# Exact scatter counts in attention's opening, and output steps ahead of the next sum in the shared stage

## The diff under test

In SyncE's `step` the second and third loads of `xa` are issued at the start of the units 1 and 3 and no longer at their end. Before it loads into `xst`, SyncE waits in the first units for the count of the very scatter that read this half (8 and 16) where it waited for one or two batches more (16 and 20). In GpSimd's `pair` of the shared stage the two steps `o` and `ob` of the pair before stand ahead of this pair's sum `sx`, and no longer behind it.

```diff
--- before.py
+++ after.py
@@ -395,21 +395,21 @@
 
             def step(i, w):
                 m, b = w % 2, i * (RING // 2) + w // 2
+                if isinstance(i, int) and i == 0 and w in (1, 3):
+                    sp.wait_ge(xr_ready, 4 if w == 1 else 12)
+                    load_early(w // 2 + 1)
                 if m == 1 and not (isinstance(i, int) and RING * i + w == 1):
                     sp.wait_ge(normed, count(i, w, 1, -1))
                     store_s(b - 1)
                 if m == 0 and exists(i, w, 8):
                     sp.wait_ge(xt_ready, b + 3)
                     if not (isinstance(b, int) and b < 1):
-                        sp.wait_ge(xr_ready, b * 4 + 12)
+                        sp.wait_ge(xr_ready, {1: 8, 2: 16}[b] if isinstance(b, int) and b < 3 else b * 4 + 12)
                     rows(b + 4, w // 2 % 2, xst, xst_in)
                 if exists(i, w, 1):
                     max_rows(i, w + 1)
                 if exists(i, w, AHEAD - 1):
                     pack(i, w + AHEAD - 1)
-                if isinstance(i, int) and i == 0 and w in (1, 3):
-                    sp.wait_ge(xr_ready, 4 if w == 1 else 12)
-                    load_early(w // 2 + 1)
 
             def store_s(b):
                 sp.dma_start(s_d[bass.ds(b * N, N), :].rearrange("(j p) c -> p j c", p=P), sst[:, :, :])\
@@ -624,9 +624,6 @@
                         g.indirect_dma_start(out=rb[:, p, j, :], out_offset=None, in_=ys_d,
                                              in_offset=bass.IndirectOffsetOnAxis(ap=idx3[:, p, j:j + 1], axis=0))\
                          .then_inc(r_in[p], 16)
-                if now:
-                    pool.wait_ge(fin_in[p], h * 48 + 48)
-                    g.tensor_tensor(sx[:, p, :, :], sl[:, p, :, :], nl[:, p, :, :], ALU.add).then_inc(s_added, 1)
                 if last:
                     pool.wait_ge(z_silu, b)
                     pool.wait_ge(s_added, b)
@@ -634,6 +631,9 @@
                     pool.wait_ge(gated, b)
                     wait(pool, o_out[p1], h1 * 16)
                     g.tensor_tensor(ob[:, p1, :, :], o1[:, p1, :, :], xl[:, p1, :, :], ALU.add).then_inc(o_done, 1)
+                if now:
+                    pool.wait_ge(fin_in[p], h * 48 + 48)
+                    g.tensor_tensor(sx[:, p, :, :], sl[:, p, :, :], nl[:, p, :, :], ALU.add).then_inc(s_added, 1)
             pair.engine = pool
             shared_pairs(pair)
```

## The computation

```python
# x: 16 x 256 x 256 fp32; 16 heads of 16; 8 experts, 256 -> 2*512 -> 256
xn = layernorm(x)                                  # no scale, no shift
q, k, v = (xn @ Wq + bq), (xn @ Wk + bk), (xn @ Wv + bv)   # split into heads
att = softmax(q k^T / 4)                           # per batch entry and head
s = att v + xn
# feed-forward, top 1 of 8 experts for each of the 4096 tokens
logits = xn @ router_w.T
e, score = argmax(logits), sigmoid(max(logits))
routed = (up * silu(gate)) @ down_proj[e]          # gate, up = (xn*score) @ gate_up_proj[e]
shared = silu(xn @ shared_gate_w) * (xn @ shared_up_w) @ shared_down_w
out = x + s * silu(shared + routed)
```

## Baseline

| what | value |
|---|---|
| time, median of 3 runs | 759.06 us (753.37 to 762.98) |
| profiled execution: time, span | 751.95 us, 750.4 us |
| TensorE (PE) busy | 667.5 us (89%) |
| VectorE (DVE), ScalarE (ACT), GpSimd (POOL) busy | 437.2, 329.5, 297.1 us |
| TensorE's mean granted clock | 0.929 of full |
| granted clock in 100 to 120, 120 to 140, 140 to 160 us | 1.00, 0.83, 1.00 |
| TensorE's wait for the rows of maxima (`QP<-mm`), 84 to 165 us | 5.5 us, once |
| SyncE issues the second `xa<-xn_d` | at 109.33 us |
| SyncE issues `late<-xn_d` (the line of `rows`), next rows of maxima | at 119.82 us, at 120.29 us |
| TensorE's waits for `x<-xn_d` (the tokens `x2`), 560 to 750 us | 12.8 us in 10 waits |
| GpSimd's waits for `xl<-in_x` ahead of `sx`, 560 to 750 us | 40.8 us in 14 waits |

### Profiler output for the unedited kernel

One profiled execution on the slowest core, in us unless ns is written; L12 is line 12 of the kernel. 1 busy time (PEld: TensorE's weight loads), 2 busy tenths in 40 slices (PEclk: granted clock), 3 DMA queues, 4 the chain that ended last, 5 costly groups with the idle time before them and its releaser, 6 DMA issues.

```text
span 750.4 us, 17259 instructions
## 1 busy us (share of the span) xinstructions
PE 667.5 (89%) x5438; PEld 545.1 (73%) x5439; DVE 437.2 (58%) x933; ACT 329.5 (44%) x693; POOL 297.1 (40%) x330
## 2 busy tenths in 40 slices
PE   0778596999999999998999999999999998888992
PEld 0456474767777767665578888888889998888991
DVE  6765975888888888886034444444444444443431
ACT  1341264767777777766533332233333333332331
POOL 8000055444361727000002566666002565556664
PEclk9775588999999999999589999999999999999997
DMA  8463465777676868541026243441113444553443
GB/s 273 154 175 66 85 172 130 191 155 181 150 187 141 199 151 186 131 120 27 30 81 215 61 133 133 134 140 56 56 49 103 145 129 134 156 167 126 150 131 99
DMA packets 90236, 99.45 MB, mean 133 GB/s; under 512 B 9712, under 2 KB 84336, under 8 KB 90192
## 3 DMA queue, kind: packets, MB, share of 16 engines
q1 hardware_dynamic: 83200, 76.98, 38.9%
q0 software_dynamic: 6992, 21.90, 9.2%
HBM read 50.34 MB, written 22.81 MB: 97 GB/s over the span
## 4 chain that ended last, share of the span: by engine, by line
PE 61%; issue 13%; POOL 10%; DVE 7%; DMA 3%; SPq 3%; ACT 2%; POOLq 0%; DVEq 0%; ACTq 0%
PE ps L1389 22%; PE ps L1230 10%; PE ps L1137 9%; PE ps L1254 7%; PE ps L1184 6%; PE ps L1191 3%; POOL rb L624 3%; POOL o L633 3%; POOL sx L629 2%; SPq L360 2%; DVE mx L967 2%; PE ps L1416 2%; DMA xa<-xn_d 1%; DMA s_d<-sst 1%; PE ps L1153 1%
## 5 line engine op out<-in xcount | busy, mean ns | idle before, releaser
L967 DVE TENSOR_REDUCE mx<-ps 128x2 f32<-128x512 f32 x256 | 164.6, 678 | 38.9 <-PE ps L1206 38.5
L1230 PE MATMUL ps<-QP,KP 50*128 50x256 f32 x512 | 104.5, 324 | 9.7 <-DMA QP<-mm 5.5
L1230 PEld LDWEIGHTS ps<-QP,KP 50*128 50x128 f32 x512 | 74.8, 197 | 43.5 <-issue 14.7
L1206 PE MATMUL ps<-KP,QP 48*128 48x256 f32 x512 | 104.3, 324 | 2.2 <-DVE mx L967 2.0
L1389 PE MATMUL ps<-WHI,xTf 128*128 x312 | 101.8, 408 | 0.6 <-ACT xTf L756 0.6
L1416 PE MATMUL ps<-xT,SHI 128*128 128x256 f32 x512 | 89.2, 287 | 0.9 <-ACT xT L777 0.8
L718 ACT ACTIVATE PT<-ps 128x512 f32<-128x512 f32 x128 | 69.6, 595 | 31.0 <-PE ps L1230 30.8
L718 ACT ACTIVATE late<-ps 128x512 f32<-128x512 f32 x128 | 72.3, 588 | 20.0 <-PE ps L1230 20.0
L534 POOL DMA_DIRECT2D WRAW<-in_wgu x16 | 9.1, 567 | 180.5 <-PE ps L1389 122.7
L1206 PEld LDWEIGHTS ps<-KP,QP 48*128 48x128 f32 x512 | 74.6, 196 | 4.0 <-DVE mx L967 3.2
L1416 PEld LDWEIGHTS ps<-xT,SHI 128*128 128x128 f32 x512 | 74.5, 196 | 1.3 <-issue 1.0
(11 more groups left out here) (164 smaller groups left out, 1324.5 us busy)
## 6 DMA issues: line engine op xcount, KB each, us to landing
QP<-stag SPq DMA_DIRECT2D x96, 128.0 KB, 3.5
KP<-stag SPq DMA_DIRECT2D x96, 128.0 KB, 4.1
WRAW<-in_wgu POOLq DMA_DIRECT2D x16, 512.0 KB, 4.9
xin<-xs_d SPq DMA_DIRECT2D x39, 128.0 KB, 2.1
ys_d<-yb SPq DMA_DIRECT2D x39, 128.0 KB, 1.7
x_all<-in_x SPq DMA_DIRECT2D x4, 1024.0 KB, 9.5
xn_d<-xnr SPq DMA_DIRECT2D x8, 512.0 KB, 2.9
late<-xn_d SPq DMA_DIRECT2D x16, 256.0 KB, 3.4
```

Of the source, the lines that this page charges most:

```text
L967: v.reduce_max(mx[:, w % 2, 2 * hp:2 * hp + 2, j], SA[c % 3], AX.X).then_inc(s_reduced, 1)
L1206: return mmul(SA[c % 3][:, h, :], q[:, col + j * P:col + (j + 1) * P], k[:, col:col + N], start=True, stop=True, tile_position=(HALF * (s ...
L1230: return mmul(ps[:, ST + c % 2, h * N:(h + 1) * N], k[:, col + kt * P:col + (kt + 1) * P], q[:, col:col + N], start=True, stop=True, tile_ ...
```

## A guess before measuring

TensorE was taken to bound both stages, but to wait for transfers hanging on GpSimd through SyncE's queue. Opening 6.5 us plus shared stage 15.5 us gave 22 us from 759, or 737 us, range 728 to 749.

## On the chip

Faster: a run takes 4.5% less time than it did.

The kernel after takes 721.64 us (715.75 to 723.83, four runs), the kernel before, with one more run on the same chip, 756.21 us (751.58 to 762.98): a ratio of 0.955, 95% interval 0.9457 to 0.9643. The profiled executions have spans of 750.4 and 719.9 us, so 30.5 us of the difference can be followed in the traces.

The account below looks back on a forecast made before the run.

Parts of the forecast that it names:

- this mechanism: Shared stage: `ob` frees `xl`, loads are issued, the next `sx` waits 3.13 us, `o` and `ob` run behind it.
- the size of the pair after: Shared stage: a pair falls from 10.68 to 9.5 us, about 1.2 us on each of 13 pairs, 15.5 us.
- come just in time: Shared stage: tokens, asked for after `gz` and two GpSimd steps, arrive just in time for TensorE; pair 9.5 us.
- the reserve in the opening of attention: Attention's opening: 6.5 of 8.84 us lost counted as gain; the remainder put down to GpSimd's own work and other queueing.
- The feared cost: Shared stage: GpSimd stands at `z_silu` before the sum, pair 11.2 us, opening gains nothing, 765 us; chance of slower 0.03.

Follow-up runs that it names:

- the tokens ahead in the queue: Kernel before, with SyncE asking for x2 ahead of its output-step wait and the loads sl, nl, xl; 765.71 us against 755.92, ratio 1.0184.

## Afterwards

### Why the time fell, and why the prediction was too small

**The main cause: the shared stage's loop through GpSimd, 17.9 of 30.5 us.** In the kernel before, a pair's output step `ob` let SyncE issue the next loads, GpSimd then stood at the sum `sx` until `xl` had landed (40.8 us in 14 waits), and only behind that sum did the next output steps run. Each pair paid the latency of a transfer: 10.68 us, against 9.1 us of TensorE's own work. With the output steps ahead of the sum these waits are 1.1 us, the pair takes 9.25 us, and TensorE sets it. With this reordering alone, the kernel took 729.3 us against 755.92 (ratio 0.9725, 95% interval 0.958 to 0.9871), its pair 9.20 us. With the old order and TensorE's tokens asked for a pair earlier, TensorE did its first pairs in 9.09 us each, at full clock throughout, but GpSimd's still took 10.34 us with 38.2 us of waits for `xl`, and the kernel took 749.21 us against 754.81. So the loop was the limit, and TensorE's late tokens and the dips of its clock in that stage were results of it. The prediction had this mechanism right.

**The first step that failed: the size of the pair after.** The prediction put the pair at 9.5 us, as 9.29 us of TensorE's work and some 0.2 us because its tokens would "come just in time". In the kernel after TensorE's transposes are 9.12 us apart where it doesn't wait, its waits for tokens came to 2.9 us in four waits, and the pair to 9.25 us. The first 13 of the 15 steps between the sixteen output steps `ob` took 138.96 us and take 119.95 us: 19.0 us gained where 15.5 were forecast. The last two steps gave 0.7 us, and ahead of the first `ob` 1.8 us were lost, which makes 17.9 us, 2.4 more than forecast. With the reordering alone the stage shortened by 20.0 us.

**The second step that failed: the reserve in the opening of attention, 9.3 us gained for 6.5 forecast.** SyncE's queue sends its transfers in a fixed order, and the rows of maxima for the next unit stood until 120.29 us behind a load that waited for a scatter two further on than its buffer needs. The prediction said so, but it counted only 6.5 of the 8.84 us lost and kept 2.3 us back for GpSimd's own work and other queueing. The traces show the lower clock in that place: TensorE waited 5.5 us for the rows, its grant fell to 0.50 from 122 to 128 us, and that cost about 2.7 us more (an estimate from the grants), so 8.2 us hang on the one wait. The six units now take 50.37 us, the pace of the six behind them (50.67 us). With SyncE's part alone they took 50.87 us; with the exact counts alone, in one execution, 50.97 us; with the early load alone, also in one, 52.01 us. Either half would have done nearly all of it. (The second load stood behind eight other issues of that unit, not nine; nothing in the sum hangs on it.)

The Trainium skill, "DMA: Bandwidth & Descriptors", section "Anatomy of one DMA — SWDGE (gpsimd) path", says that the DMA engines don't wait on semaphores: such a wait is made by the issuing sequencer ahead of dispatch. The trace agrees as far as it goes: while SyncE waited for the scatter until 119.82 us, the rows of maxima behind it weren't issued, and they went out at 120.29 us.

The Trainium skill, "TensorE: Matmul & The Clock Gate", section "Part 1: The HAM clock gate (the "warmup" mystery)", says that "the default state is throttled, and activity releases the throttle", between 1.2 and 2.4 GHz. The rows agree in direction: around and after the 5.5 us wait the grant was 0.50, which is 1.2 GHz, from 122 to 128 us, and it was 1.00, which is 2.4 GHz, again from 130 us, after TensorE had worked on; without the wait it stayed at 1.00 from 100 to 160 us. With the reordering on GpSimd alone, where the wait was 5.4 us, it was 0.50 from 120 to 126 us.

**What was not in the sum at all.** With both terms at what they measured, the prediction's sum would give 759 - 9.3 - 17.9 = 731.8 us, inside its range of 728 to 749. So the two mis-sized terms are 5.2 of the 15.4 us between 737 and 721.64, and what carried the time out of the range is the rest, which no part of the change is shown to cause. Of it 2.8 us are the starting point: 759 us was the median of three runs, 756.21 us that of four. The traces differ by 2.3 us ahead of the six units and by 1.1 us in the rest of attention and the experts. Both are of the size that executions differ by without a change there: with the reordering on GpSimd alone, whose opening is that of the kernel before, the six units began at 96.10 us, 3.1 us sooner than in the kernel before; and its rest of attention and experts took 1.5 us more. And the medians differ by 34.6 us, 4.1 more than the profiled executions, since the one of before (751.95 us) lay below its median. What makes the time of before vary is open.

**The other side.** The feared cost was that GpSimd, now waiting for `gz` before its sum, would stretch the pair to 11.2 us. It does wait there, 26.5 us in 15 waits, but the loads for its sum were issued a pair before, the sum waits for them only once (1.1 us), and TensorE, which now sets the pace, hardly waits. So this wait costs nothing.

### What to carry to other kernels

In a loop of several engines, look for a wait on a load whose issue was released by the very step that stands behind that wait: the transfer's latency is then in every round, and swapping two independent steps on the waiting engine takes it out. Ask also whether the loop closes without the busiest engine. Here TensorE's waits for its tokens looked like the loss, but taking most of them away moved the kernel by under 1%. A count that waits for one or two batches more than the buffer needs cost nothing visible in the steady state and a stall where the pipeline filled, for everything behind it in that queue. And when one wait of TensorE holds a stretch below the pace of its later rounds, look at the granted clock behind the wait before keeping part of the difference back: here the wait of 5.5 us was worth over 8 us.

### What was not expected of the hardware

The opening's length varies between executions that have the same program there: six units took 59.66 us in the kernel before, 58.67 with GpSimd's part alone, 59.58 with the tokens a pair earlier and 65.68 with the tokens ahead in the queue. In the last, one store of `s` took 10.82 us from issue to landing, VectorE waited 5.5 us for it, and TensorE's grant, besides its dip behind the wait for the maxima, fell a second time: 0.83 in 140 to 160 us, where it was 1.00 in the kernel before. In the kernel before the same store took 7.09 us (a wait of 1.4 us), and in the kernel after the opening's longest was 5.3 us, with no wait. Chain of the run with the tokens ahead, then of the kernel before:

```profile
140.35 10.82 DMA s_d<-sst
```

```profile
143.26 7.09 DMA s_d<-sst
```

Why the store takes longer was not tried. Nor do the runs show what makes the times scatter. Among kernels with four runs, those with the new GpSimd order spread over 8.1 and 5.7 us (715.75 to 723.83 and 729.15 to 734.86), those with the old order over 9.2, 11.4 and 15.8 us. That a loop with a transfer's latency in it passes on every late landing would fit, but four runs each are few, and no run isolates it.
